# Softplus products and sums of a selective scan moved from GpSimd to VectorE through PSUM stage banks

## The diff under test

- The product `c3*u` and the sum `rl + c3` (both halves, 128x640) go from GpSimd to VectorE, as does `uu1 = dt*xi` of the second half (128x320). One operand of each is now in PSUM: ScalarE writes the polynomial's factor, then the logarithm of both halves at once, then a copy of `rl` into the banks `P_STAGE` and `R_STAGE`; the sum is written there in place.
- ScalarE copies the finished `dt` from there to SBUF. VectorE makes `u0` straight from the bank, and the copy `seed_u0` goes away. One `copy_predicated` of both halves takes the place of two.
- Both halves of the convolution go through bank `Q_STAGE`: TensorE starts the second half once `xi` of the first is written. Relu, Exp, Ln and Exp run for each half alone.
- The projection of `xi` to rows (`xd`) goes from slot 15 of `head` to slot 0 of `tail`, its copy to slot 1; some activations change their slot.

```diff
...
             def da1_of(T, s):
...
                 if s == 0:
-                    act.wait_ge(S["dt_ready"], T + 1)
+                    act.wait_ge(S["dtc_ready"], T + 1)
                 wait(act, S["scan1_done"], idx)
...
             def da0_of(T, s):
...
                 if s == 0:
-                    act.wait_ge(S["dt_ready"], T + 1)
+                    act.wait_ge(S["dtc_ready"], T + 1)
                     act.wait_ge(S["nega_ready"], 2)
...
                   scale=nega[:, T // BATCH, s:s + 1]).then_inc(S["da0_ready"], 1)
-
-            def seed_u0(n):
-                act.wait_ge(S["dt_ready"], n + 1)
-                wait(act, S["dbu0_ready"], STATES * n)
-                A(u0, dt[:, n % 2, 0, :], ACT.Copy).then_inc(S["u0c_ready"], 1)
             def diagonal(l):
...
             def head(k, n):
                 l, b = n // BATCH, n % BATCH
-                if k == 1:
+                if k == 0:
                     act.wait_ge(S["h_ready"], n + 1)
...
                     A(bank(R_STAGE), lnms[:, :], ACT.Exp, scale=-0.5).then_inc(S["rstd_ready"], 1)
-                if k in (8, 10):
-                    hf = (k - 8) // 2
+                if k in (8, 12):
+                    hf = (k - 8) // 4
                     act.wait_ge(S["convp_ready"], 2 * n + hf + 1)
-                    wait(act, S["xi_ready"], 2 * n)
-                    A(ec[:, hf, :], bank(Q_STAGE + hf), ACT.Relu,
+                    wait(act, S["xi_ready"], 2 * n + hf - 1)
+                    A(ec[:, hf, :], bank(Q_STAGE), ACT.Relu,
                       bias=cb40[:, l, hf:hf + 1]).then_inc(S["cr_ready"], 1)
-                if k == 11:
-                    act.wait_ge(S["cr_ready"], 2 * n + 2)
-                    A(ec[:, :, :], ec[:, :, :], ACT.Exp, bias=guard, scale=-1.0).then_inc(S["ce_ready"], 1)
-                if k == 12:
-                    act.wait_ge(S["ce_ready"], n + 1)
-                    A(ec[:, :, :], ec[:, :, :], ACT.Ln, bias=1.0).then_inc(S["cl_ready"], 1)
-                if k == 13:
-                    act.wait_ge(S["cl_ready"], n + 1)
-                    A(ec[:, :, :], ec[:, :, :], ACT.Exp, scale=-1.0).then_inc(S["cs_ready"], 1)
+                    act.wait_ge(S["cr_ready"], 2 * n + hf + 1)
+                    A(ec[:, hf, :], ec[:, hf, :], ACT.Exp, bias=guard, scale=-1.0).then_inc(S["ce_ready"], 1)
+                if k in (9, 13):
+                    hf = (k - 9) // 4
+                    act.wait_ge(S["ce_ready"], 2 * n + hf + 1)
+                    A(ec[:, hf, :], ec[:, hf, :], ACT.Ln, bias=1.0).then_inc(S["cl_ready"], 1)
+                if k in (10, 14):
+                    hf = (k - 10) // 4
+                    act.wait_ge(S["cl_ready"], 2 * n + hf + 1)
+                    A(ec[:, hf, :], ec[:, hf, :], ACT.Exp, scale=-1.0).then_inc(S["cs_ready"], 1)
             def tail(k, n):
-                if k == 0:
+                if k == 1:
                     act.wait_ge(S["xd_ready"], n + 1)
...
                     A(xd[0:XROWS + RANK, :], psum[0:XROWS + RANK, R_STAGE, 0:TOK], ACT.Copy).then_inc(S["row_ready"], 1)
-                if k == 1:
                     act.wait_ge(S["zp_ready"], n + 1)
...
                 if k == 5:
...
                     A(u[:, :, :], u[:, :, :], ACT.Exp, scale=-1.0).then_inc(S["u_ready"], 1)
-                    wait(act, S["dt_ready"], n)
+                    wait(act, S["rlc_ready"], n)
                     A(rl[:, :, :], bank2(Q_STAGE), ACT.Relu).then_inc(S["rl_ready"], 1)
                 if k == 6:
                     act.wait_ge(S["u_ready"], n + 1)
+                    wait(act, S["dt_ready"], n)
                     A(c3[:, :, :], u[:, :, :], ACT.Square, bias=nroot, scale=3.0 ** -0.5).then_inc(S["sqr_ready"], 1)
+                if k == 7:
                     act.wait_ge(S["sqr_ready"], n + 1)
-                    A(c3[:, :, :], c3[:, :, :], ACT.Copy, bias=13.0 / 16).then_inc(S["q_ready"], 1)
-                if k == 7:
-                    wait(act, S["pick_ready"], 2 * n)
-                    A(isbig[:, :, :], u[:, :, :], ACT.Relu, bias=nsmall).then_inc(S["mask_ready"], 1)
-                if k in (7, 10):
-                    hf = (k - 7) // 3
-                    if hf:
-                        act.wait_ge(S["pick_ready"], 2 * n + 1)
-                    elif live(n - 2):
+                    if live(n - 2):
                         act.wait_ge(S["h_ready"], BATCH + n - 1)
...
                         act.wait_ge(S["hn_ready"], n + 2)
-                    A(bank(R_STAGE), u[:, hf, :], ACT.Ln, bias=1.0).then_inc(S["lnw_ready"], 1)
+                    A(bank2(P_STAGE), c3[:, :, :], ACT.Copy, bias=13.0 / 16).then_inc(S["q_ready"], 1)
+                    wait(act, S["pick_ready"], n)
+                    A(isbig[:, :, :], u[:, :, :], ACT.Relu, bias=nsmall).then_inc(S["mask_ready"], 1)
+                if k == 9:
+                    act.wait_ge(S["c3_ready"], n + 1)
+                    A(bank2(P_STAGE), u[:, :, :], ACT.Ln, bias=1.0).then_inc(S["lnw_ready"], 1)
+                if k == 11:
+                    act.wait_ge(S["pick_ready"], n + 1)
+                    act.wait_ge(S["rl_ready"], n + 1)
+                    A(bank2(P_STAGE), rl[:, :, :], ACT.Copy).then_inc(S["rlc_ready"], 1)
+                if k == 13:
+                    act.wait_ge(S["uu1_ready"], n + 1)
+                    A(dt[:, n % 2], bank2(P_STAGE), ACT.Copy).then_inc(S["dtc_ready"], 1)
             def gate_of(k, T):
-                if k == 8:
+                if k == 6:
                     act.wait_ge(S["zc_ready"], T + 1)
...
                     A(ez[:, :, :], zc[:, T % 3], ACT.Relu, bias=guard).then_inc(S["zr_ready"], 1)
-                if k == 9:
+                if k == 10:
                     act.wait_ge(S["zr_ready"], T + 1)
                     A(ez[:, :, :], ez[:, :, :], ACT.Exp, bias=guard, scale=-1.0).then_inc(S["ze_ready"], 1)
-                if k == 12:
+                if k == 11:
                     act.wait_ge(S["ze_ready"], T + 1)
...
                 if k == 14:
...
                     if live(T + 1) and s == STATES - 1:
-                        seed_u0(T + 1)
                         da0_of(T + 1, 0)
...
+            def uu1_of(n):
+                V.wait_ge(S["dt_ready"], n + 1)
+                wait(V, S["dbu1_ready"], STATES * (n - 1))
+                V.tensor_tensor(uu1[:, n % 2, :], bank(R_STAGE), xi[:, n % 2, 1, :], ALU.mult).then_inc(S["uu1_ready"], 1)
+
             def u0_of(n):
-                V.wait_ge(S["u0c_ready"], n + 1)
-                V.tensor_tensor(u0, u0, xi[:, n % 2, 0, :], ALU.mult).then_inc(S["u0_ready"], 1)
+                V.wait_ge(S["dtc_ready"], n + 1)
+                wait(V, S["dbu0_ready"], STATES * n)
+                V.tensor_tensor(u0, bank(P_STAGE), xi[:, n % 2, 0, :], ALU.mult).then_inc(S["u0_ready"], 1)
             def head(k, n):
...
                                            ALU.mult, ALU.mult).then_inc(S["hn_ready"], 1)
-                if k == 14:
-                    V.wait_ge(S["cs_ready"], n + 1)
+                if k in (11, 15):
+                    hf = (k - 11) // 4
+                    V.wait_ge(S["cs_ready"], 2 * n + hf + 1)
                     wait(V, S["skip_done"], n - 1)
-                    for hf in range(HALVES):
-                        V.scalar_tensor_tensor(xi[:, n % 2, hf, :], bank(Q_STAGE + hf), par[:, l, P_CB + hf:P_CB + hf + 1],
-                                               ec[:, hf, :], ALU.add, ALU.mult).then_inc(S["xi_ready"], 1)
+                    V.scalar_tensor_tensor(xi[:, n % 2, hf, :], bank(Q_STAGE), par[:, l, P_CB + hf:P_CB + hf + 1],
+                                           ec[:, hf, :], ALU.add, ALU.mult).then_inc(S["xi_ready"], 1)
             def tail(k, n):
-                if k in (9, 11):
-                    hf = (k - 9) // 2
-                    V.wait_ge(S["lnw_ready"], 2 * n + hf + 1)
+                if k == 8:
+                    V.wait_ge(S["q_ready"], n + 1)
+                    V.tensor_tensor(c3[:, :, :], bank2(P_STAGE), u[:, :, :], ALU.mult).then_inc(S["c3_ready"], 1)
+                if k == 10:
+                    V.wait_ge(S["lnw_ready"], n + 1)
+                    V.wait_ge(S["mask_ready"], n + 1)
                     V.wait_ge(S["c3_ready"], n + 1)
-                    V.wait_ge(S["mask_ready"], n + 1)
                     V.sem_inc(S["gate"], 1)
-                    V.copy_predicated(c3[:, hf, :], isbig[:, hf, :].bitcast(U32), bank(R_STAGE)).then_inc(S["pick_ready"], 1)
+                    V.copy_predicated(c3[:, :, :], isbig[:, :, :].bitcast(U32), bank2(P_STAGE)).then_inc(S["pick_ready"], 1)
+                if k == 12:
+                    V.wait_ge(S["rlc_ready"], n + 1)
+                    V.wait_ge(S["pick_ready"], n + 1)
+                    V.tensor_tensor(bank2(P_STAGE), bank2(P_STAGE), c3[:, :, :], ALU.add).then_inc(S["dt_ready"], 1)
             def gate1(T):
...
                         gate2(T - 1)
```

(43 more changed lines are left out.)

## What the kernel has to compute

```python
def mamba_block(x, ip_w, cw, cb, xp_w, dtp_w, dtp_b, A_log, Dp, op_w):
    xz = jnp.einsum('bsd,ed->bse', x, ip_w)
    xi, z = jnp.split(xz, 2, axis=-1)
    conv = depthwise_causal_conv(xi, cw, 4 taps) + cb
    xi = jax.nn.silu(conv)
    dt, Bm, Cm = jnp.split(jnp.einsum('bse,fe->bsf', xi, xp_w), [DR_, DR_ + DS_], axis=-1)
    dt = jax.nn.softplus(jnp.einsum('bsr,er->bse', dt, dtp_w) + dtp_b)
    dA = jnp.exp(dt[..., None] * -jnp.exp(A_log))
    dBu = dt[..., None] * Bm[:, :, None, :] * xi[..., None]
    # for every channel and state, over the tokens:  h = dA * h + dBu;  y = sum over states of h * C
    y = (y + xi * Dp) * jax.nn.silu(z)
    return jnp.einsum('bse,de->bsd', y, op_w)
for l in range(4):
    h = h + mamba_block(rmsnorm(h, norm_w[l]), ...)
```

## Baseline

| | |
|---|---|
| time, median of 3 (lowest, highest) | 1015.07 us (1013.9, 1016.5) |
| profiled execution, its time; its span | 1017.73 us; 1014.3 us |
| mean granted TensorE clock | 0.912 |
| busy, share of the span: TensorE | 833.8 us, 82% |
| VectorE | 750.5 us, 74% |
| GpSimd | 696.3 us, 69% |
| ScalarE | 624.0 us, 62% |
| first scan starts | 48.35 us |

### Its profile

One profiled execution on the slowest core, in us unless ns is written; L12 is line 12 of the kernel. 1 busy time (PEld: TensorE's weight loads), 2 busy tenths in 40 slices (PEclk: granted clock), 3 DMA queues, 4 the chain that ended last, 5 costly groups with the idle time before them and its releaser, 6 DMA issues. The chain is left out here.

```text
span 1014.3 us, 11540 instructions
## 1 busy us (share of the span) xinstructions
PE 833.8 (82%) x3124; PEld 506.8 (50%) x3124; DVE 750.5 (74%) x1334; ACT 624.0 (62%) x1360; POOL 696.3 (69%) x606
## 2 busy tenths in 40 slices
PE   3687798877988878788787887766899999998978
PEld 2344554444544445454453543433556665667953
DVE  1287888977889887788887987888487777747723
ACT  2575766857668676676675866655376756644523
POOL 1299999999999999999999999999300000003300
PEclk9797978989789889888898999889899999999979
DMA  2558342533416324253242441500000000000000
GB/s 70 239 192 289 124 157 91 203 106 109 158 60 233 124 88 157 77 189 125 87 165 91 168 157 53 194 15 1 0 1 1 1 0 0 2 1 1 1 0 21
DMA packets 16083, 95.15 MB, mean 94 GB/s; under 512 B 3188, under 2 KB 5592, under 8 KB 7832
## 3 DMA queue, kind: packets, MB, share of 16 engines
q1 hardware_dynamic: 16024, 94.48, 26.9%
HBM read 93.30 MB, written 1.18 MB: 93 GB/s over the span
## 5 line engine op out<-in xcount | busy, mean ns | idle before, releaser
L1344 PE MATMUL psum<-hc,ident 128*128 128x320 f32 x1024 | 370.2, 499 | 106.5 <-POOL hc L1245 105.9
L1245 POOL TENSOR_TENSOR hc<-hs,bc 128x640 f32<-128x640 f32 x256 | 395.9, 1547 | 5.0 <-DVE hs L1118 2.5
L1344 PEld LDWEIGHTS psum<-hc,ident 128*128 128x128 f32 x1024 | 204.8, 213 | 257.0 <-POOL hc L1245 180.3
L1118 DVE TENSOR_TENSOR_SCAN hs<-psum,drive 128x320 f32<-128x320 f32 x256 | 209.3, 818 | 103.6 <-POOL drive L1236 54.5
L1236 POOL TENSOR_TENSOR drive<-uu,bc 128x320 f32<-128x320 f32 x256 | 222.7, 870 | 2.1
L937 ACT ACTIVATE psum<-dt,nega 128x320 f32<-128x320 f32 x256 | 134.5, 526 | 122.2 <-DVE hs L1118 120.9
L1111 DVE TENSOR_TENSOR_SCAN hs<-drive,psum 128x320 f32<-128x320 f32 x256 | 204.9, 800 | 0.1
L946 ACT ACTIVATE drive<-dt,nega 128x320 f32<-128x320 f32 x256 | 138.6, 547 | 0.0
L384 POOL COPY dt<-hs 128x256 f32<-128x256 f32 (+1 forms) x8 | 3.1, 398 | 183.0 <-DVE hc L353 170.5
L1128 DVE TENSOR_TENSOR psum<-psum,bc 128x320 f32<-128x320 f32 x256 | 122.0, 476 | 1.5
L1303 PE MATMUL psum<-hn,wtap 128*128 128x320 f32 x256 | 82.8, 451 | 4.7 <-ACT rl L1006 3.1
(11 more groups left out here) (147 smaller groups left out, 1181.5 us busy)
## 6 DMA issues: line engine op xcount, KB each, us to landing
bc<-x_scratch SPq DMA_DIRECT2D x64, 1280.0 KB, 6.4
wtap<-w_taps SPq DMA_DIRECT2D x4, 512.0 KB, 7.7
win<-w_in SPq DMA_DIRECT2D x4, 256.0 KB, 6.8
wq<-w_q SPq DMA_DIRECT2D x2, 512.0 KB, 8.9
wo<-w_o SPq DMA_DIRECT2D x2, 512.0 KB, 12.9
x_scratch<-xd SPq DMA_DIRECT2D x16, 40.0 KB, 1.5
h<-xT SPq DMA_DIRECT2D x1, 512.0 KB, 4.0
wout<-w_out SPq DMA_DIRECT2D x4, 128.0 KB, 6.0
```

Of the source, the lines that this page charges most:

```text
L1118: V.tensor_tensor_scan(hs[:, s % NBUF, 1, :], bank(DA1_BANK), dbu1[:, s % NBUF, :], 0.0, ALU.mult, ALU.add).then_inc(S["scan1_done"], 1)
L1245: pool.tensor_tensor(hc[:, s % NBUF], hs[:, s % NBUF], c_s, ALU.mult).then_inc(S["hc_ready"], 1)
L1344: i = mm(bank(Y_BANK + hf), ident[:, :], hc[:, s % NBUF, hf, :], start=False, stop=s == STATES - 1)
```

## A guess before measuring

The prediction took GpSimd to bound the recurrence before the change and VectorE's waits after it. From 1015 us, 46 saved in the recurrence and 5 lost at the start gave 974 us, 8 times in 10 between 956 and 1000.

## Measured

Run time went down by 2.8%.

The changed kernel takes 987.64 us (median of 4; 986.69 to 990.58) against 1015.79 us: 0.9724 of the time before, 95% interval 0.9691 to 0.9758, 28 us less. Its profiled execution has a span of 985.4 us against 1014.3 us.

The account below looks back on a forecast made before the run.

Parts of the forecast that it names:

- This step of the prediction: Recurrence: GpSimd, busy 49.87 of 50 us, sets the pace; the change takes 3.95 us a step from it.
- The floor: Recurrence: GpSimd's own pace after the change, 37.8 us a step; at most 57 us saved, so at least 958 us.
- The gain in pace: Recurrence: some 38.5 us a step after the change, 3.1 us saved in each of 15 steps, 46 us.
- 0.7 us a step above the floor: Recurrence: VectorE's waits, not GpSimd, set the pace, at some 38.5 us a step against GpSimd's 37.8.
- VectorE nearly full: Recurrence: VectorE at 36.4 us a step against GpSimd's 37.8, with two more ScalarE copies ahead of some `da1`.
- its way to a slower kernel: Recurrence: single bank chains TensorE, ScalarE, VectorE; 4.5 us more waits a step would give about 1040 us; slower 0.09.
- The start: Before the recurrence: second convolution half waits for the first's sigmoid chain, first `dt` for the second half; 5 us lost.

## Review

### Why the prediction was right, and which of its terms missed

**The main cause.** The kernel got 28 us faster because the engine that paced the recurrence, GpSimd, lost 3.95 us of work a step (the `c3*u` product, the `dt` sum and `uu1`), in 15 of 16 steps. It had been busy 49.87 of 50 us. With three operations of the same shapes put back on GpSimd and all else of the change left in, the kernel took 1011.6 us against 987.6. Its recurrence took 647.4 us: 601.1, which is what a kernel needs in which GpSimd waits for almost nothing, and the 15 steps of 3.1 us that they added. This step of the prediction held. The Trainium skill, page "GPSIMD Engine Reference", section "3.1 Elementwise — side-by-side cycle accounting", puts a two-input operation on GpSimd at about twice VectorE's time; the traces agree, with 1.54 us against 0.80 for 128x640.

**The floor.** The prediction put GpSimd's own pace after the change at 37.8 us a step. With `xi` of the first convolution half written one slot earlier, GpSimd was busy 396.5 of 400 us and the recurrence took 601.1 us, 255 slots at 16 a step: 37.7 us a step. That held too. The changed kernel itself needs 622.1 us, 39.0 a step, where 38.5 was forecast and 41.4 was before.

**The gain in pace was put at 46 us and is 37.8.** The prediction took 0.7 us a step above the floor for what VectorE would wait; it is 1.4, 21.0 us in all (622.1 - 601.1). It named the right wait, the scans' for ScalarE's decays `da1`, but not what causes it: it held VectorE nearly full and two added copies on ScalarE to blame. VectorE was not full. Cutting the `c3*u` product or the `dt` sum on VectorE to 8 columns a half, which leaves most values out, left the time at 987.8 us both times, and with one instruction moved VectorE did all its work at 379.0 busy of 400 us in a kernel 24 us faster. What costs the 21 us is the chain that the single bank of the two convolution halves makes: the second waits on TensorE for `xi` of the first, ScalarE waits up to 4.7 us for its sum, and `da1` of slot 13, behind it in ScalarE's order, comes late, in the step shown so that the scan starts 2.78 us late and `hc` 1.52 us late. With `xi` of the first half written one slot earlier, and nothing else changed, the kernel took 963.9 us. The prediction had this chain only as its way to a slower kernel, at 4.5 us a step beyond the 0.7 that it allowed; it is real, and with it all of GpSimd's waits come to 1.4. The 0.7 was allowed for another cause, so that it came this near is luck.

**Part of that chain is TensorE's clock.** In one step TensorE had stood idle for 2.47 us ahead of the second half, and in the 3.8 us behind that its granted clock was 0.53 to 0.59, close to the 1.2 GHz level: the two taps took 2.47 us, where they take 1.24 at full clock. With `xi` one slot earlier it waited 0.83 us, stayed at 1.00, and they took 1.34 us. The Trainium skill says in "TensorE: Matmul & The Clock Gate", section "What's actually happening", that the clock is either of the two levels and falls when the engine was idle; by that rule an idle time saved pays twice here, and the trace agrees (2.47 against 1.34 us). A wait alone does not do it: in three of fourteen steps, one of them with a wait of 2.23 us, the clock stayed at 1.00, the scan stopped for only 1.09 us and GpSimd did not wait. In a step with a wait of 2.15 us and a clock of 0.66 behind it the scan stopped for 2.79 us and GpSimd for 1.22. All of GpSimd's waits at this place lie in the eleven steps with the low clock. So by this trace the late `xi` together with the slow clock makes the loss; no run changed the clock alone.

**The start was put at 5 us and is 8.8.** The prediction's cause, that the second convolution half of the first sequence waits for the sigmoid of the first and `dt` for both, costs 4.5 us by the traces, near its 5. What it left out are waits in ScalarE's order while the second sequence is prepared: 2.1 us where the logarithm for the pick stands behind the first half's Relu, and 2.1 more where the copy of `dt` stands behind the second half's Relu. The first scan starts at 57.1 us, not at 48.4. This rests on single traces, in which such a start is known to about 2 us; no run took it apart.

**The sum.** 1015 - 46 + 5 = 974 us was forecast. With the measured terms it is 1015.8 - 37.8 + 8.8 = 986.8 against 987.6 measured. Both terms missed the same way, by 8 and 4 us, and the range of 956 to 1000 was wide enough for both.

What stays open is another remedy: a place of its own for the second half's sum was not tried, as every bank is in use, and by the Trainium skill ("PSUM — Partial Sum Buffer", section "PSUM bank collisions raise a hardware error") two engines may not access one bank at the same time on the same partitions, in other columns either. No run here shows that.

### What to carry to other kernels

Before moving work off the engine that paces, work out its new floor, and then look for waits that the old pace hid or that the new order makes: an instruction that waits on a shared engine holds up everything behind it in that engine's order, here a decay that the scans need. A wait like that may cost more than the work moved, and go with a one-line reordering: one slot was worth 24 us here, almost as much as the whole change. Whether an engine is full is asked by shortening its work: if its idle time grows by as much, it was not the one that paces.

### What the runs showed of the hardware

A GpSimd product of 128x640 takes 1.54 us with two different inputs, but 1.27 us when both inputs and the output are the same tile (128x320: 0.87 and 0.72 us). That the output is also an input is not enough for this: the product `c3*u` of the kernel before was written over `c3` and took 1.54 us. The tile of the shorter one held only zeros, which no run separates from its being read twice. As a stand-in for the work taken away it was 18% short.

The granted TensorE clock can fall behind a short wait in a busy loop, and the wait's length does not decide it alone: behind 2.15 us without work it was 0.66 over the next 5 us, behind 2.23 us at the same place of another step 1.00.
